# Last expert stage: 23 slots of 256 rows and 8 of 128 with a table of experts and first rows, in place of 31 slots of 256

## The chip, the cores and the metric

The kernel runs on one core of a Trainium2 chip. The metric is the device time of one execution in microseconds (us). Three runs of the kernel before stand at the start.

## What is computed

The input is x of shape 8 x 512 x 375; a hidden state h of 8 x 375 rows (3000) of 256 numbers goes through five layers, all in float32. The last one is this case's: a mixture of 8 experts, two for each row, and beside it a shared feed-forward that all rows pass through. Cut to that:

```python
def _L1_ffn_ref(hidden_states, gate_W, w1_e, w3_e, w2_e, w1_s, w3_s, w2_s):
    # D = 256, F = 1024, E = 8 experts, K = 2 of them for each row
    probs = softmax(flat @ gate_W.T)
    top_v, top_i = top_k(probs, K)
    gates = zeros((T, E)).at[arange(T)[:, None], top_i].set(top_v)
    g = silu(einsum('td,edf->etf', flat, w1_e))
    u = einsum('td,edf->etf', flat, w3_e)
    out_e = einsum('etf,efd->etd', g * u, w2_e)
    routed = einsum('te,etd->td', gates, out_e)
    shared = ...  # silu(x w1_s) * (x w3_s), times w2_s, over 8
    return 0.5 * shared + 0.5 * routed

h = tok(x); h = h + attn0(norm(h)); h = h + experts0(norm(h))
h = h + attn1(norm(h)); h = h + _L1_ffn_ref(norm(h), ...)
```

## The kernel before

One program is written out for five queues: TensorE (`pe`), VectorE (`v`, DVE in the profile), ScalarE (`act`, ACT), GpSimd (`pool`, POOL) and the DMA-issuing SP (`sp`). Each runs its own list in order and waits on semaphores by hand; eight barriers part the stages, and all queues meet at each. `Fori` is a hardware loop.

**The shared feed-forward with the routing (barrier 6 to 7).** TensorE runs `feed_forward(1, ...)`: six groups of 500 rows, two by two; each group has 8 units f, up products at L681 into four PSUM banks, and after two groups the down products at L694. ACT takes silu of a unit, DVE multiplies (L1484). Two units can be under way, since unit n waits for `hid1_ready` of unit n-2. Between these multiplications `experts` on DVE calls the routing of the last layer at fixed places: `below_maximum`, `softmax`, `rank_experts`, `choose`, and ahead of unit 1 of the second group `find_all`. That calls `find_rows` (L1431 to L1448: for each choice of each row its place among the rows sorted by expert) and `find_experts` (L1452 to L1464: for each slot its expert), halves the gates (L1640) and then counts up `routed`. Every operation there goes through `chain` (`Count`), which waits for the one before. `routed` releases POOL's 48 indirect transfers `send_rows` (L1149), which scatter the normed rows into `xs_dram` sorted by expert, and SP's first weights.

**The sorted rows.** Each expert's rows begin at a multiple of SR, and the rest of the last multiple is filled with empty rows whose number points nowhere (`xs_dram` is filled with them at the start). With SR = 256, 6000 choices and 8 experts there are at most (6000 + 8 x 255) // 256 = 31 such pieces, the slots. All 31 are run, whether they hold rows or not; slot n's rows begin at n x SR and `slot_expert[n]` names its expert.

**The last expert stage (barrier 7 to 8).** Slot n uses buffer n % 2 of everything. SP loads its rows (`slot_rows`, L490), reads its expert into a register (`value_load`, L479), loads w1 and w3, 2048 KB (L482, when the up products of slot n-2 are done), and w2, 1024 KB (L486, when the results of slot n-2 are done). TensorE's order is written out: `turn_rows(n+1)` (4 transposes of 128x128, L877), `slot_hidden(n, REST)` (units 2 to 7), `slot_hidden(n+1, FIRST)` (units 0 and 1), `slot_result(n)`. A unit is 4 products (w1 and w3, two chunks of 128 of the 256 inputs each) with 128x128 of the weights held and the slot's 256 rows moving (L889); a product in float32 is two MATMUL instructions in the profile. Both halves of a unit lie in one bank, bank f % 2; ACT takes silu (L1061), DVE multiplies (L1653, `shid_ready`), and TensorE waits for the multiplication of unit f-2 before unit f. `slot_result` has for each of the two tiles of 128 rows 8 products with the hidden rows held and w2's 256 columns moving (L899). ACT copies the results out (L1067), and POOL scatters them tile by tile into `ys_dram` (L1215), after it has copied the row numbers to `place` (L1210), for which it waits until the scatters of slot n-2 have landed. The loops run two slots a turn.

**Behind barrier 8** SP loads the results of both choices back (L519), DVE adds them with their gates (L1666), SP stores.

An earlier stage (barrier 4 to 5) runs the experts of layer 0 in slots of 128 rows in a loop of six, with other code (L764 to L787, ACT L1004, DVE L1511).

## Time and profile before

| | |
|---|---|
| runs, us | 2922.86, 2917.49, 2920.88; median 2920.88 |
| profiled execution | span 2925.8 us, 38476 instructions (the page gives no other time of it) |
| TensorE busy | 2214.4 us, 76% of the span |
| DVE, ACT, POOL busy | 1178.0, 688.3, 637.5 us |
| shared feed-forward, first up product to the last expert stage | 1923.4 to 2173.0 us |
| last expert stage on TensorE | 2176.9 to 2837.3 us |
| DMA | 226.60 MB, mean 77 GB/s |

The span runs from the first instruction to the last. PE in a row is TensorE's MATMUL instructions, PEld its weight loads, SPq SP's queue. Matmuls overlap, so the mean duration of one (380 ns at L889) is longer than the step from one to the next; in the chain of waits the pieces stand end to end, and a piece divided by its count is the step. L306 is the barrier. "issue" is time in which an engine waited for nothing that the profile shows. The granted clock is 1.00 at 2.4 GHz and 0.50 at 1.2 GHz.

### The profile page before, as it was taken

Reading aid. Unit: us, or ns where it says so; the run is one execution under the profiler, and the core shown is the slowest. Engines: PE = TensorE matmul, PEld = TensorE weight load, DVE = VectorE, ACT = ScalarE, POOL = GpSimd, SP = SyncE. Lnnn points to the kernel's source line nnn. Section 1 sums busy time; section 2 is a strip of 40 time slices with the busy share of each in tenths; the row PEclk is TensorE's granted clock in tenths of the full one; section 3 lists DMA queues with packets and bytes.
Section 4 is the critical chain, followed back from the end, with each engine's and each line's share of the span. In section 5 each row is a group of like instructions: output and inputs, shape, how many; then the busy total and the mean of one; then the engine's idle time right before and its main releaser. Section 6 shows DMA issues by size and latency. Waiting matters only on the chain.

```text
span 2925.8 us, 38476 instructions
## 1 busy us (share of the span) xinstructions
PE 2214.4 (76%) x10689; PEld 1729.8 (59%) x10690; DVE 1178.0 (40%) x3544; ACT 688.3 (24%) x1707; POOL 637.5 (22%) x849
## 2 busy tenths in 40 slices
PE   7000798999999998430788256789999999999970
PEld 6000576777777776420566134546668888888860
DVE  4000575777777776710344247841111111111112
ACT  1000233334334433100233134311111212112110
POOL 0000221222222221176444234316000101010100
PEclk9555899999999999575899677889999999999995
DMA  4745551000000000042344211113014444444413
GB/s 155 73 58 59 59 60 26 1 0 0 0 0 0 0 1 11 18 151 75 109 126 120 79 57 51 63 43 88 0 54 180 170 179 168 171 173 164 172 63 118
DMA packets 112896, 226.60 MB, mean 77 GB/s; under 512 B 22133, under 2 KB 92801, under 8 KB 104371
## 3 DMA queue, kind: packets, MB, share of 16 engines
q1 hardware_dynamic: 86176, 188.60, 24.0%
q0 software_dynamic: 26640, 37.13, 4.1%
q8 instruction: 27, 0.44, 0.1%
q14 instruction: 53, 0.43, 0.0%
HBM read 185.51 MB, written 66.49 MB: 86 GB/s over the span
## 4 chain that ended last, share of the span: by engine, by line
PE 39%; POOL 5%; DMA 5%; DVE 3%; issue 3%; SPq 2%; POOLq 1%; ACT 1%; PEldq 0%; PEld 0%; DVEq 0%; ACTq 0%
PE bank L889 15%; PE bank L899 7%; PE bank L681 5%; DMA arena<-expert_results 4%; PE bank L772 4%; POOL expert_rows L1149 3%; PE bank L694 3%; PE bank L787 1%; POOLq L306 1%; SPq L519 1%; ACT arena L1028 1%; PE bank L764 1%; SPq L460 1%; POOL arena L1181 1%; PE bank L554 1%
## 5 line engine op out<-in xcount | busy, mean ns | idle before, releaser
L585 PE MATMUL bank<-arena 128*125 128x384 f32 (+1 forms) x768 | 289.6, 501 | 238.3 <-POOL arena L1110 235.1
L889 PE MATMUL bank<-arena 128*128 128x256 f32 x1984 | 435.2, 380 | 0.8 <-issue 0.8
L889 PEld LDWEIGHTS bank<-arena 128*128 128x128 f32 x1984 | 375.7, 191 | 51.3 <-issue 1.2
L1653 DVE TENSOR_TENSOR arena<-bank,arena 128x256 f32<-128x256 f32 x248 | 105.4, 425 | 550.8 <-ACT arena L1061 550.8
L585 PEld LDWEIGHTS bank<-arena 128*125 128x125 f32 x768 | 132.0, 191 | 293.6 <-issue 241.7
L959 ACT ACTIVATE arena<-bank 125x125 f32<-125x125 f32 (+2 forms) x384 | 145.4, 379 | 478.8 <-PE bank L613 478.3
L622 PEld LDWEIGHTS bank<-arena 125*125 125x125 f32 x1536 | 223.4, 189 | 51.5 <-DVE normed L1334 8.5
L604 PE MATMUL bank<-arena 128*125 128x125 f32 (+2 forms) x768 | 228.4, 379 | 2.0 <-DVE arena L1318 1.6
L1116 POOL TENSOR_TENSOR arena<-arena 125x128 f32<-125x128 f32 x192 | 89.0, 463 | 630.3 <-DVE arena L1310 630.3
L899 PE MATMUL bank<-arena 128*128 128x256 f32 x992 | 219.2, 379 | 1.0 <-issue 1.0
L622 PE MATMUL bank<-arena 125*125 125x65 f32 (+1 forms) x1536 | 212.5, 261 | 6.5 <-DVE normed L1334 6.5
L899 PEld LDWEIGHTS bank<-arena 128*128 128x128 f32 x992 | 188.4, 190 | 26.9 <-issue 1.4
L1300 DVE TENSOR_TENSOR arena<-bank,normed 125x128 f32<-125x128 f32 (+1 forms) x192 | 56.0, 292 | 365.5 <-PE bank L585 364.0
L681 PE MATMUL bank<-normed_T,arena 128*128 (+1 forms) x432 | 188.1, 597 | 19.0 <-DVEq L306 17.3
L953 ACT ACTIVATE arena<-arena 125x125 f32<-125x125 f32 (+2 forms) x384 | 190.8, 497 | 14.7 <-DVE arena L1325 13.2
L1215 POOL DMA_INDIRECT expert_results<-arena,place x62 | 60.5, 976 | 597.3 <-ACT arena L1067 587.8
L1149 POOL DMA_INDIRECT expert_rows<-normed,row_of_choice x144 | 171.5, 1191 | 54.3 <-issue 52.1
L1325 DVE CUSTOM_DVE_ANT_0 arena<-bank,arena 125x125 f32<-125x125 f32 (+2 forms) x384 | 158.4, 413 | 34.1 <-issue 29.8
L1061 ACT ACTIVATE arena<-bank 128x256 f32<-128x256 f32 x248 | 95.0, 383 | 325.6 <-PE bank L889 325.6
L764 PE MATMUL bank<-ident,arena 128*128 128x128 f32 x218 | 44.1, 285 | 149.7 <-DMA arena<-expert_rows 131.8
L613 PE MATMUL bank<-ident,arena 125*125 125x125 f32 x768 | 152.0, 279 | 6.7 <-issue 5.4
L803 PE MATMUL bank<-normed_T,arena 128*128 128x375 f32 (+1 forms) x256 | 112.1, 594 | 59.4 <-ACT normed_T L932 34.3
(156 smaller groups left out, 3173.2 us busy)
## 6 DMA issues: line engine op xcount, KB each, us to landing
arena<-ffn_w_dram SPq DMA_DIRECT2D x31, 2048.0 KB, 7.8
arena<-ffn_w_dram SPq DMA_DIRECT2D x31, 1024.0 KB, 4.9
expert_rows<-empty_row_dram SPq DMA_DIRECT2D x1, 14006.5 KB, 252.8
arena<-expert_rows SPq DMA_DIRECT2D x109, 128.5 KB, 2.1
arena<-expert_results SPq DMA_DIRECT2D x32, 375.0 KB
expert_rows<-empty_row_dram SPq DMA_DIRECT2D x1, 7967.0 KB, 386.3
arena<-expert_rows SPq DMA_DIRECT2D x31, 257.0 KB, 3.2
arena<-ffn_w_dram SPq DMA_DIRECT2D x1, 6144.0 KB, 23.5
```

What stands on the lines that cost most here:

```text
L585: m = pe.matmul(bank[(w.par + t) % 2][0:P, 0:UW], xtb[:, c, t * P:(t + 1) * P], win[:, c, bass.ds(w.hp * UW, UW)], start=(c == 0), stop=(c ...
L604: pe.matmul(bank[4 + g % 2][0:P, 0:(qt + 1) * P], qT[:, w.par, h, qt * P:(qt + 1) * P], kT[:, w.par, 0:(qt + 1) * P], start=True, stop=Tru ...
L613: m = pe.transpose(bank[6][0:P, j * P:(j + 1) * P], pr[:, w.par, h, o:o + P], ident[0:P, 0:P])
L622: m = pe.matmul(bank[7][0:P, g * (HD + 1):(g + 1) * (HD + 1)], ptT[:, g % 2, j * P:(j + 1) * P], vv[:, bass.ds(w.hp, 1), j, h, :].rearrang ...
L681: m = pe.matmul(bank[bk + r][:, 0:GN], w(i, c, f), XT[:, c, bass.ds((2 * gg + j) * GN, GN)], start=(c == 0), stop=(c == DC - 1))
L772: m = pe.matmul(bank[2 + i % 2][0:SR0, 0:2 * F0].rearrange("p (w n) -> p w n", w=2), rowsT0[:, i % 2, c, :], w0[:, bass.ds(up_expert, 1), ...
L889: m = pe.matmul(bank[f % 2][:, q * SR:(q + 1) * SR], w(i, c, f), xsT[:, i, c, :], start=(c == 0), stop=(c == DC - 1))
L899: m = pe.matmul(bank[4 + 2 * i + a_][:, 0:D], shid[:, i, f, a_ * 128:(a_ + 1) * 128], w1_2(i, f), start=(f == 0), stop=(f == FC1 - 1))
L953: act.activation(pr[:, w.par, h, o:o + wd], sm[:, g % 2, 0:wd], ACT.Exp, bias=nmax[:, g % 2:g % 2 + 1], scale=-1.0).then_inc(s("exped"), 1)
L959: act.activation(ptT[:, g % 2, 0:wd], bank[6][0:P, 0:wd], ACT.Copy).then_inc(s("ptT_ready"), 1)
L1149: pool.indirect_dma_start(out=rows_dram, out_offset=bass.IndirectOffsetOnAxis(ap=places[:, k, t:t + 1], axis=0), in_=XN[:, t, :], in_offse ...
L1325: v.tensor_tensor_reduce(sm[:, g % 2, 0:wd], bank[4 + g % 2][0:P, 0:wd], mk[:, 3 * P - wd:3 * P], -SCALE, BIG, ALU.add, ALU.min, nmax[:, g ...
```

## The change

SR becomes 128: each expert's rows now begin at a multiple of 128, at most 54 such pieces (`UNITS`). A wide slot takes two pieces that follow each other in one expert, 256 rows; a narrow one takes one, 128 rows. There are WIDE = 6000 // 256 = 23 wide and E1 = 8 narrow slots, still 31, in a fixed order: in each turn of four three wide and one narrow, seven turns, then wide, wide, narrow (`wide(i)`). The loops of the last stage run four slots a turn on all five queues, with the number of tiles of each slot as a constant in the code. In a narrow slot the transposes, the moving rows of the up products, silu, multiplication, down products, copies, and scatters are of one tile. The weights of a slot are loaded as before.

Which expert a slot has, and at which row it begins, now comes from two tables, `slot_expert` and `slot_start`. `find_slots` on DVE makes them in place of the second half of `find_experts`: from the number of pieces of each expert it takes the pairs, hands pairs to the wide slots in order while there are any, and what is left, odd pieces and pairs over, to the narrow slots; a slot with nothing begins at the empty rows behind all pieces. SP reads a slot's first row with a second `value_load` ahead of its rows. POOL and TensorE count the results before a slot with `results_before`, as slots no longer have two tiles each. ACT's and DVE's loops in the stage change in the same way as TensorE's (left out below).

```diff
@@ -28,10 +28,15 @@
 GN = GT * P
 NG = TT // GT
 TOPK0, TOPK1 = 4, 2
-SR0, SR = 128, 256
+SR0, SR = 128, 128
 
 SLOTS0 = (TOPK0 * B * N + E0 * (SR0 - 1)) // SR0
-SLOTS = (TOPK1 * B * N + E1 * (SR - 1)) // SR
+UNITS = (TOPK1 * B * N + E1 * (SR - 1)) // SR
+WIDE = TOPK1 * B * N // (2 * SR)
+SLOTS = WIDE + E1
+TURN = 4
+WHOLE = SLOTS // TURN
+assert WIDE + E1 == TURN * WHOLE + 3 and WIDE == 3 * WHOLE + 2 and UNITS == 2 * WIDE + E1
 MOST0, MOST1 = -(-B * N // SR0), -(-B * N // SR)
 LAG = 5
 RING = 6
...
         dest = ctx.enter_context(nc.sbuf_tensor("dest", [P, TOPK0, TT], mybir.dt.int32))
         xs0_dram = nc.dram_tensor("expert_rows0", [SLOTS0 * SR0, RW], F32, kind="Internal").ap()
         ys0_dram = nc.dram_tensor("expert_results0", [TOPK0 * B * N, D], F32, kind="Internal").ap()
-        xs_dram = nc.dram_tensor("expert_rows", [SLOTS * SR, RW], F32, kind="Internal").ap()
+        xs_dram = nc.dram_tensor("expert_rows", [(UNITS + 2) * SR, RW], F32, kind="Internal").ap()
         ys_dram = nc.dram_tensor("expert_results", [TOPK1 * B * N, D], F32, kind="Internal").ap()
         g0w = sb("gate0_w", [128, DC, E0])
...
                 run(n // RING, n % RING)
+
+        def wide(i):
+
+            return i % TURN < 3 and i != SLOTS - 1
+
+        def results_before(m, i):
+
+            return (2 * TURN - 1) * m + 2 * i
+
...
 
-            def slot_rows(slot, i):
-                sp.dma_start(xs[:, i], xs_dram[bass.ds(slot * SR, SR), :].rearrange("(a p) n -> p a n", p=128))\
+            def slot_rows(slot, i, tiles):
+                first = sp.value_load(slot_start[0:1, bass.ds(slot, 1)], min_val=0, max_val=UNITS * SR)
+                sp.dma_start(xs[:, i, 0:tiles],
+                             xs_dram[bass.ds(first, tiles * SR), :].rearrange("(a p) n -> p a n", p=128))\
                     .then_inc(s(f"xs_ready{i}"), 16)
 
             sp.wait_ge(s("routed"), 1)
             slot_weights(0, 0, True)
             sp.wait_ge(s("rows_sent"), 16 * TOPK1 * TT)
             barrier(sp, 7)
-            slot_rows(0, 0)
-            slot_rows(1, 1)
+            slot_rows(0, 0, 2)
+            slot_rows(1, 1, 2)
             slot_weights(1, 1, True)
-            with sp.Fori(0, (SLOTS - 3) // 2) as ss_:
-                for i in range(2):
-                    slot = 2 * ss_ + (2 + i)
-                    sp.wait_ge(s("slot_turned"), slot - 1)
-                    sp.wait_ge(s("place_ready"), slot - 1)
-                    slot_rows(slot, i)
-                    slot_weights(slot, i)
-            sp.wait_ge(s("slot_turned"), SLOTS - 2)
-            sp.wait_ge(s("place_ready"), SLOTS - 2)
-            slot_rows(SLOTS - 1, 0)
-            slot_weights(SLOTS - 1, 0)
-            for i in range(2):
-                n = (SLOTS + 1 - i) // 2
-                for a_ in range(2):
-                    sp.wait_ge(s(f"y_sent{i}{a_}"), 16 * n)
+
+            def next_slot(slot, i, tiles):
+                sp.wait_ge(s("slot_turned"), slot - 1)
+                sp.wait_ge(s("place_ready"), slot - 1)
+                slot_rows(slot, i % 2, tiles)
+                slot_weights(slot, i % 2)
+
+            for i in (2, 3):
+                next_slot(i, i, 1 + wide(i))
+            with sp.Fori(1, WHOLE) as m:
...
 
-            def turn_rows(slot, i):
+            def turn_rows(slot, i, tiles):
                 pe.wait_ge(s(f"xs_ready{i}"), slot * 8 + (16 - 8 * i))
                 pe.wait_ge(s("xsT_ready"), slot + 1)
                 for c in range(DC):
-                    for a_ in range(2):
-                        m = pe.transpose(bank[2 + i][:, (2 * c + a_) * 128:(2 * c + a_ + 1) * 128],
+                    for a_ in range(tiles):
+                        m = pe.transpose(bank[2 + i][:, (tiles * c + a_) * 128:(tiles * c + a_ + 1) * 128],
                                          xs[:, i, a_, c * 128:(c + 1) * 128], ident[:, :])
                 m.then_inc(s("slot_turned"), 1)
 
-            def slot_hidden(slot, i, units):
+            def slot_hidden(slot, i, units, tiles):
+                rows = tiles * SR
                 if units[0] == 0:
                     pe.wait_ge(s(f"w13_ready{i}"), slot * 8 + (16 - 8 * i))
                     pe.wait_ge(s("xsT_ready"), slot + 3)
@@ -886,34 +910,39 @@
                     pe.wait_ge(s("shid_ready"), slot * FC1 + f + 1)
                     for q, w in enumerate((w1_1, w1_3)):
                         for c in range(DC):
-                            m = pe.matmul(bank[f % 2][:, q * SR:(q + 1) * SR], w(i, c, f), xsT[:, i, c, :],
+                            m = pe.matmul(bank[f % 2][:, q * rows:(q + 1) * rows], w(i, c, f), xsT[:, i, c, 0:rows],
                                           start=(c == 0), stop=(c == DC - 1))
                     m.then_inc(s("slot_up"), 1)
 
-            def slot_result(slot, i):
+            def slot_result(slot, i, tiles, results):
                 pe.wait_ge(s(f"w2_ready{i}"), slot * 8 + (16 - 8 * i))
                 pe.wait_ge(s("shid_ready"), (slot + 1) * FC1 + 2)
-                pe.wait_ge(s("ysb_ready"), 2 * slot + 2)
-                for a_ in range(2):
+                pe.wait_ge(s("ysb_ready"), results + 3)
+                for a_ in range(tiles):
                     for f in range(FC1):
                         m = pe.matmul(bank[4 + 2 * i + a_][:, 0:D], shid[:, i, f, a_ * 128:(a_ + 1) * 128], w1_2(i, f),
                                       start=(f == 0), stop=(f == FC1 - 1))
                 m.then_inc(s("slot_out"), 1)
 
 
-            turn_rows(0, 0)
-            slot_hidden(0, 0, FIRST)
...
+                if after:
+                    turn_rows(n + 1, (i + 1) % 2, after)
+                slot_hidden(n, i % 2, REST, tiles)
+                if after:
+                    slot_hidden(n + 1, (i + 1) % 2, FIRST, after)
+                slot_result(n, i % 2, tiles, results_before(m, i))
+
+            with pe.Fori(0, WHOLE) as m:
+                for i in range(TURN):
+                    run_slot(m, i, 1 + wide(i), 1 + wide((i + 1) % TURN))
+            run_slot(WHOLE, 0, 2, 2)
+            run_slot(WHOLE, 1, 2, 1)
+            run_slot(WHOLE, 2, 1, 0)
             barrier(pe, 8)
 
...
             send_rows(TOPK1, pos_k, xs_dram, "rows_sent", TOPK0)
             barrier(pool, 7)
 
-            def send_results(slot, i, first=False):
-
+            def send_results(m, k, tiles):
+
+                slot, i, results = TURN * m + k, k % 2, results_before(m, k)
+                first = isinstance(m, int) and m == 0 and k < 2
                 pool.wait_ge(s(f"xs_ready{i}"), slot * 8 + (16 - 8 * i))
                 if not first:
-                    for a_ in range(2):
-                        pool.wait_ge(s(f"y_sent{i}{a_}"), slot * 8 - 8 * i)
+                    pool.wait_ge(s(f"y_sent{i}0"), slot * 8 - 8 * i)
+                    pool.wait_ge(s(f"y_sent{i}1"), slot * 8 if i == 0 else 16 * m + (16 if k == 3 else 0))
                 pool.sem_inc(s("unused"), 1)
-                pool.tensor_copy(place[:, i, :], xs[:, i, :, D].bitcast(mybir.dt.uint32)).then_inc(s("place_ready"), 1)
+                pool.tensor_copy(place[:, i, 0:tiles], xs[:, i, 0:tiles, D].bitcast(mybir.dt.uint32))\
+                    .then_inc(s("place_ready"), 1)
                 pool.wait_ge(s("place_ready"), slot + 1)
...
+                def find_slots():
+
+                    units, paired, paired_end, wides, rest, rest_end, origin, spare = (
+                        R.pairs[:, j, :] for j in range(8))
+                    wide_no, narrow_no = slotno[0:1, 0:WIDE], slotno[0:1, 0:E1]
+                    chain(v.tensor_copy(units, R.nslots[0:1]))
+                    chain(v.tensor_reduce(paired, R.over[0:1, :, 1:R.most:2], AX.X, ALU.add))
+                    chain(v.tensor_tensor_scan(paired_end, ones_e[0:1], paired, 0.0, ALU.mult, ALU.add))
+
+                    chain(v.tensor_tensor(spare, paired_end, paired, ALU.subtract))
+                    chain(v.tensor_scalar(wides, spare, -1.0, float(WIDE), ALU.mult, ALU.add))
+                    chain(v.tensor_scalar(wides, wides, 0.0, None, ALU.max))
+                    chain(v.tensor_tensor(wides, wides, paired, ALU.min))
+                    chain(v.tensor_scalar(rest, wides, -2.0, None, ALU.mult))
+                    chain(v.tensor_tensor(rest, rest, units, ALU.add))
+                    chain(v.tensor_tensor_scan(rest_end, ones_e[0:1], rest, 0.0, ALU.mult, ALU.add))
+                    chain(v.tensor_scalar(R.base[0:1], R.base[0:1], 1.0 / R.rows, None, ALU.mult))
+
+                    chain(v.tensor_scalar(origin, spare, -2.0, None, ALU.mult))
+                    chain(v.tensor_tensor(origin, origin, R.base[0:1], ALU.add))
+
+                    chain(v.tensor_tensor(spare, rest, rest_end, ALU.subtract))
+                    chain(v.tensor_tensor(spare, spare, R.base[0:1], ALU.add))
+                    chain(v.tensor_scalar(wides, wides, 2.0, None, ALU.mult))
+                    chain(v.tensor_tensor(spare, spare, wides, ALU.add))
+                    experts, begin = R.expert, R.begin
+                    for number, end, origins, step, most, places in (
+                            (wide_no, paired_end, origin, 2.0, WIDE, [(k, 3) for k in range(3)]),
+                            (narrow_no, rest_end, spare, 1.0, E1, [(3, 1)])):
+                        ended, chosen = R.ended[:, 0:most], R.pick[:, 0:most]
+                        chain(v.tensor_tensor(ended, end.unsqueeze(1).to_broadcast([1, most, R.e]),
+                                              number.unsqueeze(2).to_broadcast([1, most, R.e]), ALU.is_le))
+                        chain(v.tensor_reduce(experts[:, 0:most], ended, AX.X, ALU.add))
+
+                        chain(v.tensor_scalar(chosen[:, :, 0:1], ended[:, :, 0:1], -1.0, 1.0, ALU.mult, ALU.add))
+                        chain(v.tensor_tensor(chosen[:, :, 1:R.e], ended[:, :, 0:R.e - 1], ended[:, :, 1:R.e],
+                                              ALU.subtract))
+                        chain(v.tensor_tensor(chosen, chosen, origins.unsqueeze(1).to_broadcast([1, most, R.e]),
+                                              ALU.mult))
+                        chain(v.tensor_reduce(begin[:, 0:most], chosen, AX.X, ALU.add))
+                        chain(v.scalar_tensor_tensor(begin[:, 0:most], number, step, begin[:, 0:most],
+                                                     ALU.mult, ALU.add))
+
+                        chain(v.tensor_scalar(ended[:, :, 0], experts[:, 0:most], float(R.e), None, ALU.is_lt))
+                        chain(v.tensor_scalar(begin[:, 0:most], begin[:, 0:most], float(UNITS), None, ALU.subtract))
+                        chain(v.tensor_tensor(begin[:, 0:most], begin[:, 0:most], ended[:, :, 0], ALU.mult))
+                        chain(v.tensor_scalar(begin[:, 0:most], begin[:, 0:most], float(UNITS), float(R.rows),
+                                              ALU.add, ALU.mult))
+                        chain(v.tensor_scalar(experts[:, 0:most], experts[:, 0:most], float(R.e - 1), None, ALU.min))
+
+                        for k, each_turn in places:
+                            n = len(range(k, SLOTS - 1, TURN))
+                            for table, found in ((R.experts, experts), (slot_start, begin)):
+                                chain(v.tensor_copy(table[:, k:SLOTS - 1:TURN],
+                                                    found[:, k % 3:k % 3 + each_turn * (n - 1) + 1:each_turn]))
+                        if most == E1:
+                            for table, found in ((R.experts, experts), (slot_start, begin)):
+                                chain(v.tensor_copy(table[:, SLOTS - 1:SLOTS], found[:, E1 - 1:E1]))
+
                 def find_experts():
+
+                    if k == 1:
+                        find_slots()
+                        return
 
                     chain(v.tensor_tensor(R.ended, R.end[0:1].unsqueeze(1).to_broadcast([1, R.slots, R.e]),
                                           slotno[0:1].unsqueeze(2).to_broadcast([1, R.slots, R.e]), ALU.is_le))
...
 
-            def slot_units(slot, i):
+            def slot_units(slot, i, tiles):
+                rows = tiles * SR
                 for f in range(FC1):
                     v.wait_ge(s("slot_silu"), slot * FC1 + f + 1)
-                    v.tensor_tensor(shid[:, i, f, :], bank[f % 2][:, SR:2 * SR], ssg[:, f % 2, :], ALU.mult)\
+                    v.tensor_tensor(shid[:, i, f, 0:rows], bank[f % 2][:, rows:2 * rows], ssg[:, f % 2, 0:rows], ALU.mult)\
                         .then_inc(s("shid_ready"), 1)
 
```

## Rows read from the trace of the kernel before

**Rows 1.** Page, part 2: granted TensorE clock in tenths, 40 slices of the span.
```profile
PEclk9555899999999999575899677889999999999995
```

**Rows 2.** Windows: length, busy us by engine (PE to POOL), clock, DMA share, GB/s.
```profile
1450.00:1500.00 50.00, 44.87 (x223) 33.84 (x222) 21.82 (x100) 16.27 (x49) 24.19 (x25) 1.00 0.41 124
...
1917.00:1925.00 8.00, 7.74 (x32) 6.90 (x32) 0.71 (x3) 1.76 (x3) 0.82 (x2) 0.50 0.04 9
...
2178.00:2842.00 664.00, 657.61 (x3096) 578.16 (x3096) 105.37 (x248) 130.87 (x341) 66.47 (x92) 1.00 0.45 163
```

**Rows 3.** Chain in order of time, last expert stage: start us, us, what.
```profile
2176.85 1.09 PE bank L877 x4
...
2178.73 5.34 PE bank L889 x16
...
2184.51 13.82 PE bank L889 x64
...
2198.32 6.91 PE bank L899 x32
...
2205.23 0.44 PE bank L877 x4
```

**Rows 4.** Groups by shape, whole run: busy us, mean ns, idle before.
```profile
L604 PE MATMUL bank<-arena 128*125 128x250 f32 x256 | 76.2, 379 | 0.0
...
L604 PE MATMUL bank<-arena 128*125 128x125 f32 x256 | 48.9, 272 | 2.0 <-DVE arena L1318 1.6 <-DVE arena L1325 0.4
...
L1061 ACT ACTIVATE arena<-bank 128x256 f32<-128x256 f32 x248 | 95.0, 383 | 325.6 <-PE bank L889 325.6
...
L1004 ACT ACTIVATE arena<-bank 128x128 f32<-128x128 f32 x109 | 30.3, 278 | 72.9 <-PE bank L772 72.9
...
L1653 DVE TENSOR_TENSOR arena<-bank,arena 128x256 f32<-128x256 f32 x248 | 105.4, 425 | 550.8 <-ACT arena L1061 550.8
...
L1511 DVE TENSOR_TENSOR arena<-bank,arena 128x128 f32<-128x128 f32 x109 | 31.8, 292 | 256.7 <-ACT arena L1004 256.7
```

**Rows 5.** Chain in order of time, shared feed-forward with the routing on DVE.
```profile
1923.42 30.08 PE bank L681 x64
...
1963.22 0.41 DVE arena L1452
...
1964.30 0.18 DVE slot_expert L1464
...
1964.50 0.20 DVE gate_of_choice L1640
...
1964.89 0.69 DVE arena L1484
...
2010.29 53.65 PE bank L681 x128
```

**Rows 6.** Timeline of TensorE there: start, us, what, idle before.
```profile
1965.63 1.94 PE L681 MATMUL bank<-normed_T,arena 128*128 128x500 f32 x4 [1.42 <-DVE arena L1484]
```

**Rows 7.** Waits of SP's queue: us in total, times, longest us.
```profile
SPq L482 <- PE bank L889: 176.1, 29, 15.6
...
SPq L490 <- DVEq L306: 127.3, 1, 127.3
```

**Rows 8.** Timeline of SP between the shared feed-forward and the first slot.
```profile
2173.96 0.90 SPq L490 DMA_DIRECT2D arena<-expert_rows  x2
...
2175.61 0.35 SPq L482 DMA_DIRECT2D arena<-ffn_w_dram  x1
```

**Rows 9.** DMA issues: count, KB each, median us from issue to landing.
```profile
arena<-ffn_w_dram SPq DMA_DIRECT2D x31, 2048.0 KB, 7.8
arena<-ffn_w_dram SPq DMA_DIRECT2D x31, 1024.0 KB, 4.9
```

**Rows 10.** Timeline of POOL at the end of the last expert stage.
```profile
2839.88 0.97 POOL L1215 DMA_INDIRECT expert_results<-arena,place  x1 [0.30 <-issue]
```

**Rows 11.** Chain in order of time, stage of the first experts .
```profile
1455.53 1.18 issue
```

117 lines of the change are left out of this document (63 added, 54 removed).

## The prediction

> **What bounds the kernel now.** I read the page's clock slices first, then the windows, then the chain of waits in order of time, then the groups by shape, and last what SP waits for. In the last quarter of the slices TensorE has its upper clock level [rows 1], and the window over the last expert stage shows it busy for 657.61 of 664 us at a granted clock of 1.00, with the DMA engines at 0.45 [rows 2]. In the chain every slot is the same three pieces: 64 instructions at L889 in 13.82 us (the 32 up products of 256 columns, two instructions each, 0.216 us per instruction), 32 at L899 in 6.91 us (the 16 down products) and 4 transposes in 0.44 us [rows 3]. That is 21.17 us, 31 times over, and no wait stands between the pieces. So this stage is worth what its TensorE instructions take, and nothing that ACT, DVE, POOL or the queues do in it costs anything as long as it stays covered.
>
> **Removed: half the columns of eight slots.** 31 slots stay, but 8 of them are one tile of 128 rows. The up products of such a slot remain 64 instructions, with 128 moving columns in place of 256. No row has exactly this product. The nearest are the scores product, whose mean is 379 ns at 250 columns and 272 ns at 125 [rows 4], 107 ns less for half the columns, so 0.216 becomes about 0.109 us; and the transposes, which move 128 columns with a fresh weight load each and stand 0.44 / 4 = 0.11 us apart [rows 3]. I take 0.109. The down products halve in number (L899 loops over tiles), 16 instructions at 0.216, and so do the transposes.
> Narrow slot: 64 x 0.109 + 16 x 0.216 + 2 x 0.11 = 6.98 + 3.46 + 0.22 = 10.66 us. Saved: 8 x (21.17 - 10.66) = 84.1 us.
>
> **Given back inside the narrow slots.** Up product, silu and multiplication share two PSUM banks, so unit f+2 waits for the multiplication of unit f. In a wide slot TensorE needs 1.73 us per unit and never sees that wait. At 128 columns the ring is: last matmul 0.272, silu of 128x128 0.278 (L1004), multiplication 0.292 (L1511) [rows 4], and three hand-overs of 0.04 to 0.05 us as between the end of the multiplication at L1484, 1964.89 + 0.69, and the TensorE instruction behind it at 1965.63 [rows 5, 6]: 0.97 us, and the first weight load, which then no longer runs ahead, makes it about 1.07. TensorE comes back to the bank 9 x 0.109 = 0.98 us after it issued that last matmul. It is short by 0.09 us, twice within the slot and once into the slot behind it. Going from a wide slot into a narrow one, the wide unit's ring is 0.38 + 0.383 (L1061) + 0.425 (L1653) [rows 4] plus the hand-overs and the weight load, 1.42 us, against 0.216 + 8 x 0.109 = 1.09: short by 0.33. Together 3 x 0.09 + 0.33 = 0.6 us per narrow slot, 4.7 us in all. Bounds: nothing, if the hand-overs pipeline better, and 8 us, if each of the eight units is short by 0.1 with the entry on top. I take +4.7.
>
> **Added: the table of experts and first rows.** `find_slots` replaces four chained DVE operations by 51. They run in `find_all`, ahead of the second unit of the second group in the shared feed-forward, and each waits for the one before. On this engine a step of 31 elements takes 0.20 us (L1464 to L1640), one of 248 elements 0.44 us (0.41 and the hand-over behind it) [rows 5], so about 0.17 us plus 1.07 ns per element. Counted from the diff: 17 steps over the experts (16 at 0.20, the reduction of 96 elements 0.27) 3.5 us; the wide slots' twelve (four of 184 elements at 0.37, one of 161 at 0.34, seven at 0.20) 3.2 us and six copies 1.2 us; the narrow slots' twelve (four of 64 at 0.24, one of 56 at 0.23, seven at 0.20) 2.6 us and four copies 0.8 us. Together 11.3 us. The four removed took 1.28 us (L1452 at 1963.22 to L1640 at 1964.50) [rows 5]; `over` grows from 96 to 192 elements, twice 0.1. Net +10.2 us.
> Nothing hides it. What is queued behind these steps on DVE is the multiplication of L1484, and TensorE already stands still for 1.42 us until that is done [rows 6]: it has run its two units ahead, the cover is used up. So all 10.2 us go on the path, and TensorE's gap becomes about 11.6 us.
> After such a gap the clock is down. When TensorE had waited 4.0 us ahead of the first slot, its next 16 up instructions took 5.34 us where 3.45 is the full rate, and the 4 transposes 1.09 where 0.44 is [rows 3]: 2.5 us lost. At the start of the shared stage 64 instructions of L681 took 30.08 us where the later 128 took 53.65 [rows 5]: 3.3 us lost, with a granted clock of 0.50 in the window just ahead [rows 2]. I take +3.0, with 0 and 6 as ends.
> The rest of what waits for the table is covered: `routed` releases POOL's 48 row transfers and the first weights later, but SP, having seen all those rows sent, then waits another 127.3 us for the barrier [rows 7].
>
> **Moved on SP.** A second register load stands in front of every transfer of rows. The two that stand together now end at 2174.86, and the weights' issue, which has a register load in front of it, follows at 2175.61 [rows 8]: 0.75 us. For slot 0 nothing hides it, TensorE is waiting for these rows: +0.75. For slot 1 twice that is hidden by slot 0's first two units. Later loads fall into SP's own wait for TensorE, 29 waits and 176.1 us in sum at L482 [rows 7]; without that cover they would cost 31 x 0.75 = 23 us. Weights: w1 and w3 of slot n go out when slot n-2's last up product is done and are wanted at slot n's first one. Tightest is a narrow slot n-1: its first two units 1.74, slot n-2's down products 6.91, transposes 0.44, the remaining units 5.23, together 14.3 us, against 7.8 us from issue to landing of those 2048 KB [rows 9]. Enough, by 6.5 us. On average a turn of four slots has 3 x 21.17 + 10.66 = 74.2 us for 4 x (7.8 + 4.9) = 50.8 us of transfers. No stall is added; what would be late next is these weights.
>
> **The end.** The last slot is narrow, so one result scatter falls away behind its down products, the second of two, 0.97 us and 0.30 ahead of it [rows 10]: -1.3 us. The initial fill of the row buffer shrinks by a tenth and was hidden. POOL, ACT and DVE get no new wait in the stage; all their narrow steps are shorter.
>
> **Sum.** -84.1 + 4.7 + 10.2 + 3.0 + 0.75 - 1.3 = -66.7 us. The sum is made on the profiled execution, whose page has no time but its span, 2925.8 us, 4.9 above the median of the runs; as it is a difference I take it off the median, 2920.9 - 66.7 = 2854 us. With every term at its favourable end (0, 10.2, 0) it is -74.5 us, 2846; with every term dear (8, 10.2 + a third for strided and broadcast operands, 6) it is -57.0, 2864.
>
> **The rivals.**
> 1. The narrow slot is not narrow in time: if something other than columns paced these 64 instructions (weight loads, or the two banks handing over one unit at a time), the up part would stay near 13.82 us, and a slot save only 21.17 - 13.82 - 3.46 - 0.22 = 3.67 us. Then -29.3 + 13.2 + 0.75 - 1.3 = -16.7 us, 2904. For it speaks that no 128-column product of this layout runs now; against it the transposes at 0.11 us, which load 128 weight columns each [rows 3]. Chance 0.05.
> 2. Turning the loop costs. TensorE's loop body grows from two slots to four, roughly 400 to 770 instructions, and is run 7 times. In the stage of 128-row slots the chain shows one issue gap of 1.18 us for each turn of its loop of six slots [rows 11]; at that price 7 x 1.18 = 8.3 us, 2862. Against it: the slots of the last stage follow each other in the chain without such a piece, though every second one ends a turn. Chance 0.05. The Trainium skill, page "Runtime: NRT & Kernel Launch", section "Instruction fetch mechanics", speaks against longer bodies: a taken branch to code outside the fetched window stalls. The same section gives TensorE room for 2048 instructions; by that the body fits and there is no loss, and the gapless chain of the present, shorter loop agrees, while no row here shows a longer one.
> 3. Slower: the clock. A narrow slot has waits that a wide one lacks. If these let TensorE fall to its lower level, 1.2 GHz, for the narrow slot and the one behind it, that is 10.66 + 21.17 = 31.8 us more, eight times, and the kernel ends near 3110. The point from which it decides is 66.7 x 2 / 8 = 16.7 us at the lower level for each narrow slot. Against it stands the stage of 128-row slots: busy only 44.87 of 50 us and yet granted 1.00 [rows 2], while my narrow slot is busy for 10.66 of 11.3. Chance 0.03. The Trainium skill, page "TensorE: Matmul & The Clock Gate", section "HAM oscillation — how this bites in real kernels", speaks for it: thin tiles wait more for each unit of work, lose the clock at each wait, and should be padded instead. This case's window of 1.00 on thin slots disagrees, and no row here shows the fp32 up product thin.
>
> **How the numbers follow.** Forecast 0.86, rivals 0.05, 0.05 and 0.03, and 0.01 for no effect at all. The range takes in the bounds of the terms, rival 2 and some microseconds for the spread of the runs: 2844 to 2870. This kernel's measurement can tell about 0.2%, 6 us, from no change. Faster 0.96, within 0.2% 0.01, slower 0.03.
>
> **What would show it.** In the profile after: L889's later form in two shapes, 1472 instructions of 256 columns and 512 of 128 at 0.109 us apart; eight slots of about 11 us in the chain, the rest at 21.2; a TensorE gap of 11 to 12 us ended by DVE in the shared stage with a granted clock below 1 behind it; no SP wait turned round, that is, TensorE never waiting for weights. Wrong it would be if the chain in the last stage showed DMA pieces, if the gaps ahead of narrow units were near a microsecond each, or if the table's steps ran well above 0.2 us.

## The result and the profile after

| | before | after |
|---|---|---|
| median of the runs, us | 2921.87 (2917.49 to 2923.03) | 2837.96 (2836.78 to 2838.48) |
| span of the profiled execution, us | 2925.8 | 2836.7 |
| instructions | 38476 | 38159 |

The ratio is 0.9712, with an interval of 0.9699 to 0.9726: 83.9 us less. The forecast was 66.7 us less, 2854 us, and 2844 was the low end of its range; the kernel is 16 us faster than forecast and 6 us faster than that end.

First the last expert stage. This is the chain of the profile after in order of time (start us, us, what), to be held against [rows 3]. L900, L913 and L923 are the lines that were L877, L889 and L899.

```profile
2168.62 1.09 PE bank L900 x4
...
2176.33 13.81 PE bank L913 x64
2190.14 6.91 PE bank L923 x32
...
2218.21 0.22 PE bank L900 x2
2218.43 11.25 PE bank L913 x56
2229.68 0.04 issue
2229.72 1.16 PE bank L913 x8
2230.88 6.91 PE bank L923 x32
2237.79 0.44 PE bank L900 x4
2238.23 9.00 PE bank L913 x64
2247.23 3.45 PE bank L923 x16
```

The wide slots are what they were. The piece at 2218.43 is the end of a wide slot, its 48 instructions, followed by the first 8 of the narrow slot's 16 that are run ahead; the second 8 stand at 2229.72, 1.16 us for 8. The piece at 2238.23 is the rest of the narrow slot, 48 instructions of 128 columns, and the first 16 of the wide slot behind it: 48 x 0.109 + 16 x 0.216 = 8.69 us, and it takes 9.00.

The groups by shape in this stage, as in [rows 4] (busy us, mean ns, idle before):

```profile
L913 PE MATMUL bank<-arena 128*128 128x256 f32 x1472 | 325.0, 381 | 0.8 <-issue 0.8
...
L913 PE MATMUL bank<-arena 128*128 128x128 f32 x512 | 62.9, 279 | 0.3
...
L1753 DVE TENSOR_TENSOR arena<-bank,arena 128x128 f32<-128x128 f32 x64 | 18.6, 291 | 98.4 <-ACT arena L1091 98.4
...
L1091 ACT ACTIVATE arena<-bank 128x128 f32<-128x128 f32 x64 | 17.7, 277 | 38.6 <-PE bank L913 38.6
```

1472 and 512 are the counts that the prediction named, and 291 and 277 ns are within 1 ns of the steps of the 128-row stage that it took them from. One window over the stage (length, busy us by engine from PE to POOL, clock, DMA share, GB/s), then what TensorE waited for from 2165 to 2760 us (us in total, times, longest):

```profile
2170.00:2750.00 580.00, 578.44 (x2952) 514.60 (x2952) 96.65 (x248) 120.33 (x332) 57.74 (x83) 1.00 0.52 184
```

```profile
PE bank L900 <- DMA arena<-expert_rows: 4.7, 1, 4.7
PE bank L913 <- issue: 0.8, 1, 0.8
PE bank L923 <- issue: 0.7, 1, 0.7
```

TensorE waits for a transfer once, for the first slot's rows. The stage is bound as it was, and shorter.

The table in the shared feed-forward: the timeline of TensorE there (start, us, what, idle before), to be held against [rows 6], and the end of the chain of DVE steps, against [rows 5].

```profile
1954.50 19.20 PE L704 MATMUL bank<-normed_T,arena 128*128 128x500 f32 x40 [11.49 <-DVE arena L1583]
```

```profile
1941.98 0.20 DVE row_of_choice L1488
...
1945.58 0.35 DVE arena L1520
...
1949.06 0.17 DVE slot_start L1543
...
1953.37 0.20 DVE gate_of_choice L1739
...
1953.76 0.69 DVE arena L1583
```

The 51 steps stand between 1942.2 and 1953.4, 11.2 us; TensorE's gap is 11.49 us, ended by DVE, and the 40 instructions behind it take 19.20 us, where the same 40 before took 17.03 (the chain of before at 1965.63). The granted clock says why: it is 0.56 in the first 5 us behind the gap and 1.00 in the rest (columns as in the window above), and in before it is 1.00 over all 40.

```profile
1954.50:1959.50 5.00, 5.00 (x7) 2.25 (x8) 0.53 (x1) 0.59 (x1) 3.95 (x4) 0.56 0.78 272
1959.50:1973.70 14.20, 14.20 (x35) 6.43 (x34) 2.71 (x4) 3.38 (x5) 11.46 (x10) 1.00 0.72 231
```

So far this is the prediction's picture. The surprise lies 1600 us earlier. I cut both spans at instructions of TensorE: the input products of the first attention (L585 before, L608 after), the first and last products of the second attention (L803, L826), the last up product of the shared feed-forward (L681, L704), the first transpose of the last expert stage. The rightmost column is a second pair of profiles, taken later on one chip (runs f1 and f2 below).

| stretch | before | after | difference | difference of f1 and f2 |
|---|---|---|---|---|
| start to the first attention's first input product | 304.5 | 299.1 | -5.4 | -1.0 |
| to its last input product | 821.4 | 810.6 | -10.8 | +1.9 |
| to the second attention's first product | 561.2 | 559.3 | -1.9 | -1.5 |
| to its last product | 205.1 | 202.6 | -2.5 | -1.7 |
| to the last up product, with the table | 252.4 | 264.1 | +11.7 | +10.1 |
| to the first transpose of the last stage | 32.3 | 32.9 | +0.6 | +0.8 |
| to the end | 748.9 | 668.1 | -80.8 | -81.3 |
| span | 2925.8 | 2836.7 | -89.1 | -72.7 |

From the attention's last input product on, 72.9 us are gained; ahead of it 16.2 us, where the prediction has no term at all. What runs there is the initial fill. SP's timeline (start, us, what), before:

```profile
81.70 2.45 SPq L422 DMA_DIRECT2D expert_rows<-empty_row_dram  x1
84.19 217.85 SPq L423 DMA_DIRECT2D expert_rows<-empty_row_dram  x1
```

The same after:

```profile
80.91 2.38 SPq L440 DMA_DIRECT2D expert_rows<-empty_row_dram  x1
83.33 213.26 SPq L441 DMA_DIRECT2D expert_rows<-empty_row_dram  x1
```

And the landings among the DMA issues after (KB, us from issue to landing); before has 252.8 us for the 14006.5 KB and 386.3 us for 7967.0 KB:

```profile
expert_rows<-empty_row_dram SPq DMA_DIRECT2D x1, 14006.5 KB, 248.1
expert_rows<-empty_row_dram SPq DMA_DIRECT2D x1, 7196.0 KB, 368.6
```

The first fill, for the stage of the first experts, is issued in 2.4 us; the issue of the second, the row buffer that the change shrinks, keeps SP for over 210 us, and SP reaches barrier 1 only then. The attention starts 2.5 us after it in both. And the second fill is still in flight for the first 166 and 153 us of the attention. Windows over that part, same columns as above, before:

```profile
346.00:396.00 50.00, 43.95 (x250) 34.93 (x250) 32.72 (x108) 16.97 (x43) 9.86 (x23) 0.93 0.17 60
396.00:446.00 50.00, 41.42 (x229) 32.37 (x228) 30.78 (x102) 14.97 (x39) 10.89 (x23) 0.92 0.77 60
446.00:496.00 50.00, 45.30 (x243) 36.26 (x243) 29.68 (x99) 17.10 (x44) 7.62 (x18) 0.88 0.19 29
496.00:546.00 50.00, 48.73 (x289) 38.55 (x287) 37.01 (x121) 18.79 (x49) 11.07 (x26) 1.00 0.00 1
```

The same after:

```profile
346.00:396.00 50.00, 50.00 (x272) 39.31 (x272) 34.20 (x113) 18.76 (x48) 9.87 (x23) 0.91 0.52 60
396.00:446.00 50.00, 43.07 (x245) 34.56 (x244) 30.93 (x103) 15.86 (x41) 10.23 (x22) 0.93 1.01 60
446.00:496.00 50.00, 50.00 (x298) 39.69 (x297) 38.19 (x126) 20.43 (x52) 10.41 (x24) 1.00 0.10 8
496.00:546.00 50.00, 48.87 (x289) 38.78 (x288) 37.80 (x126) 19.42 (x50) 13.68 (x30) 1.00 0.01 1
```

In these windows TensorE runs 229 to 272 instructions in 50 us while the fill moves its 60 GB/s, and 289 to 298 when it is over. (The loss is not even; see the double fill below.) The fill ends at 84.2 + 386.3 = 470.5 us before and at 451.9 after, and the window from 446 on is the one in which the two kernels differ most.

### The profile page after: what moved, and what is told of

Its sections match the earlier page's. It is cut to its first block, busy times and chain, and to the rows that moved or that the text cites. A ratio compares the mean times of both kernels' runs of the same rounds, so it can differ in the third digit from the quotient of the medians.

```text
span 2836.7 us, 38159 instructions
## 1 busy us (share of the span) xinstructions
PE 2128.8 (75%) x10545; PEld 1663.8 (59%) x10546; DVE 1176.9 (41%) x3591; ACT 678.2 (24%) x1699; POOL 629.9 (22%) x841
## 4 chain that ended last, share of the span: by engine, by line
PE 37%; POOL 5%; DMA 5%; DVE 3%; issue 3%; SPq 2%; ACT 1%; POOLq 1%; PEldq 0%; PEld 0%; DVEq 0%; ACTq 0%
PE bank L913 13%; PE bank L923 7%; PE bank L704 6%; DMA arena<-expert_results 4%; PE bank L795 4%; POOL expert_rows L1185 3%; PE bank L717 3%; PE bank L810 1%; POOLq L315 1%; SPq L542 1%; ACT arena L1057 1%; PE bank L787 1%; SPq L478 1%; POOL arena L1217 1%; PE bank L577 1%
## 5 line engine op out<-in xcount | busy, mean ns | idle before, releaser
L608 PE MATMUL bank<-arena 128*125 128x384 f32 (+1 forms) x768 | 289.2, 501 | 232.3 <-POOL arena L1146 229.7
L913 PE MATMUL bank<-arena 128*128 128x256 f32 (+1 forms) x1984 | 385.5, 355 | 1.1 <-issue 0.8
L913 PEld LDWEIGHTS bank<-arena 128*128 128x128 f32 x1984 | 339.3, 191 | 40.1 <-DVE arena L1753 1.8
L608 PEld LDWEIGHTS bank<-arena 128*125 128x125 f32 x768 | 131.8, 191 | 287.7 <-issue 236.0
L1753 DVE TENSOR_TENSOR arena<-bank,arena 128x256 f32<-128x256 f32 (+1 forms) x248 | 96.7, 390 | 484.7 <-ACT arena L1091 484.7
L704 PE MATMUL bank<-normed_T,arena 128*128 (+1 forms) x432 | 189.1, 599 | 29.1 <-DVEq L315 17.3
L923 PE MATMUL bank<-arena 128*128 128x256 f32 x864 | 191.6, 379 | 0.7 <-issue 0.7
L1185 POOL DMA_INDIRECT expert_rows<-normed,row_of_choice x144 | 171.4, 1191 | 54.2 <-issue 52.0
L923 PEld LDWEIGHTS bank<-arena 128*128 128x128 f32 x864 | 163.6, 190 | 22.6 <-issue 0.9
L1254 POOL DMA_INDIRECT expert_results<-arena,place x54 | 52.8, 977 | 524.8 <-ACT arena L1098 517.7
L704 PEld LDWEIGHTS bank<-normed_T,arena 128*128 128x128 f32 x432 | 84.4, 196 | 130.6 <-issue 99.2
L1091 ACT ACTIVATE arena<-bank 128x256 f32<-128x256 f32 (+1 forms) x248 | 88.2, 356 | 282.8 <-PE bank L913 282.8
## 6 DMA issues: line engine op xcount, KB each, us to landing
expert_rows<-empty_row_dram SPq DMA_DIRECT2D x1, 14006.5 KB, 248.1
```

Source lines behind the costliest of these rows:

```text
L608: m = pe.matmul(bank[(w.par + t) % 2][0:P, 0:UW], xtb[:, c, t * P:(t + 1) * P], win[:, c, bass.ds(w.hp * UW, UW)], start=(c == 0), stop=(c ...
L704: m = pe.matmul(bank[bk + r][:, 0:GN], w(i, c, f), XT[:, c, bass.ds((2 * gg + j) * GN, GN)], start=(c == 0), stop=(c == DC - 1))
L913: m = pe.matmul(bank[f % 2][:, q * rows:(q + 1) * rows], w(i, c, f), xsT[:, i, c, 0:rows], start=(c == 0), stop=(c == DC - 1))
L923: m = pe.matmul(bank[4 + 2 * i + a_][:, 0:D], shid[:, i, f, a_ * 128:(a_ + 1) * 128], w1_2(i, f), start=(f == 0), stop=(f == FC1 - 1))
L1185: pool.indirect_dma_start(out=rows_dram, out_offset=bass.IndirectOffsetOnAxis(ap=places[:, k, t:t + 1], axis=0), in_=XN[:, t, :], in_offse ...
```

## The experiments

Theory A: the prediction's terms hold, and what it left out is the initial fill, which holds back the attention's start and slows the attention while it is in flight. Theory B: the fill is hidden, as the prediction said, and the terms are mis-sized; then the 84 us would stand with the fill out of the way too. The medians of the kernel before lie between 2903 and 2922 us on the occasions of these runs, so every run is compared with the before or the after beside it.

**The length of the fill, alone.** The two directions: the changed kernel with the old length (its buffer grows with the fill), and the kernel before with 768 rows of its fill moved behind barrier 2 (POOL then waits for both parts).

```diff
-            sp.dma_start(xs_dram, empty_row.partition_broadcast((UNITS + 2) * SR))
+            sp.dma_start(xs_dram, empty_row.partition_broadcast((UNITS + 8) * SR))
```

```diff
-            sp.dma_start(xs_dram, empty_row.partition_broadcast(SLOTS * SR)).then_inc(s("slots_empty"), 16)
+            sp.dma_start(xs_dram[0:28 * SR], empty_row.partition_broadcast(28 * SR)).then_inc(s("slots_empty"), 16)
             barrier(sp, 1)
             barrier(sp, 2)
+            sp.dma_start(xs_dram[28 * SR:SLOTS * SR], empty_row.partition_broadcast(3 * SR)).then_inc(s("slots_empty"), 16)
```

> The changed kernel with the initial fill of expert_rows at its old length, 7936 rows in place of 7168; nothing else differs. Theory A (the part of the gain that the sum lacked comes from this shorter fill: SP is 213 us in issuing it and the first barrier waits for SP, and while it is in flight TensorE has idle times in the first attention units that the profile gives no cause for): the attention starts some 5 us later and meets one stall of about 7 us more, with smaller shifts behind; 2838 + 16 = 2854 us, within 2846 to 2860. Theory B (placement of code or buffers, or chance from run to run, made the early stages shorter): the time stays at 2838 us, and the attention starts near 299 us.

> The kernel before with the initial fill of expert_rows cut to its first 7168 rows; the other 768 rows are filled by a transfer of their own behind the second barrier, where SP waits for nothing else. Theory A (the length of the fill ahead of the first barrier): SP reaches the first barrier some 5 us earlier and one stall less follows, 2922 - 16 = 2906 us, within 2898 to 2914. Theory B (placement or chance): 2922 us.

Measured: 2832.0 us for the first and 2900.7 for the second, where the kernel before took 2904.3 beside them. The shorter fill gave the kernel before 3.6 us (ratio 0.9974 to 0.9995), not 16. And with the long fill the changed kernel was still 72.3 us faster. (As times e1 lies below theory A's 2846 to 2860 and e2 inside its 2898 to 2914, but the kernel before beside them ran at 2904.3, not at 2921.9.) So the length counts, but for a quarter of what theory A had given it. The first sign of why: SP's issue of the second fill took 205.78 us with the *long* fill in e1 and 210.17 us with the *short* one in e2. It doesn't follow the length.

**Both fills out of the way of barrier 1.** In both kernels the two fills are issued behind barrier 1 in place of ahead of it.

```diff
+            barrier(sp, 1)
             sp.dma_start(xs0_dram, empty_row.partition_broadcast(SLOTS0 * SR0)).then_inc(s("slots0_empty"), 16)
             sp.dma_start(xs_dram, empty_row.partition_broadcast((UNITS + 2) * SR)).then_inc(s("slots_empty"), 16)
-            barrier(sp, 1)
```

> The changed kernel with both initial fills issued behind SP's first barrier in place of ahead of it. Theory A (SP's issue of the fills holds the first barrier): the attention starts near 85 us in place of 299, 215 us earlier. The fills are then in flight for some 370 us of the attention in place of 155; at 8 us lost in each 50 us, as the windows from 296 to 446 us show against those behind, 34 us go back: 2838 - 215 + 34 = 2657 us, within 2620 to 2720. Theory B (the attention start waits for something else, loads or the layer ahead of it): 2838 us. Theory C (the start moves, but the attention crawls as long as the fills are in flight, so that all is given back): 2838 us too, but with the attention's first product near 85 us.

> The kernel before with both initial fills issued behind SP's first barrier. Theory A: attention near 85 us, 2922 - 218 + 34 = 2738 us, within 2700 to 2800; and as the fills' issue is off the path in both, the distance to the changed kernel with the same move is what the prediction's own terms gave, 67 us, plus at most one stall of 7: 65 to 75 us. Theory B (something other than the fill set the early difference): the distance stays at 84 us.

Measured: 2670.1 and 2740.9 us. The attention's first input product moves from about 300 us to 90.3 and 90.2: SP's issue held it for those 209 to 214 us. Between these two kernels the distance is 70.9 us, near the prediction's 66.7 and not near 84. Theory B falls, though less by this distance than by the table of stretches: with the fills in their old place later pairs are 74.0 and 75.8 us apart (below), so the move itself takes 3 to 5 us of it. The attention from its first to its last input product now takes 852.4 us in e3, where it took 810.6: with the fill in flight for all of its first 350 us it is 42 us slower, so about 167 of the 209 us of the earlier start are kept.

**The fill twice as long, and the base beside it.** The changed kernel again, with the old length, and with 14336 rows of which nobody reads the second half.

```diff
-            sp.dma_start(xs_dram, empty_row.partition_broadcast((UNITS + 2) * SR))
+            sp.dma_start(xs_dram, empty_row.partition_broadcast(2 * (UNITS + 2) * SR))
```

> The changed kernel itself, beside the next three on one chip, where its end is the base for each of them. Both theories: ratio to the kernel before 0.970 to 0.973, about 81 to 87 us less. In theory A (the initial fill of the row buffer holds back the attention and its instructions) the last expert stage and the table of it come to the 67 us of the prediction, the rest lies between the start and the end of the fill, before 400 us of the span. In theory B (the prediction's terms are mis-sized and the fill was hidden) the last expert stage alone would be some 84 us shorter.

> The changed kernel with the fill of the row buffer at its old length, 7936 rows in place of 7168. Theory A: 768 rows of 1028 bytes more, 0.79 MB, at the 57 to 63 GB/s of the fill 13 us more of it, of which SP's issue of it holds the attention back by some 5 us and the rest is paid as one or two stalls of 6 to 8 us in the attention: 5 to 16 us more than the changed kernel beside it. Theory B: the same time to within 3 us.

> The changed kernel with its fill of the row buffer twice as long, 14336 rows, the second half of which nobody reads. The fill grows by 7.37 MB, 117 to 129 us at 57 to 63 GB/s. Theory A: SP cannot finish issuing it until most of it has gone out, so barrier 1 and the attention's start move by nearly all of that: 110 to 145 us more than the changed kernel beside it. Theory B (hidden): 0 to 5 us more, as the rows are not wanted before 1950 us of the span.

Measured: 2835.6, 2838.1 and 2874.0 us, the kernel before 2911.4. The changed kernel is 75.8 us below it by the medians, where both theories had 81 to 87 (the ratio, 0.9728, is within their 0.970 to 0.973). 768 rows cost 2.5 us, not clear of the spread of the runs (2827.1 to 2838.2 and 2836.2 to 2842.2), and twice the fill 38.4 us. Theory A had said 5 to 16 and 110 to 145 us, B at most 3 and 5. By the double fill both were wrong, and the profile of the double fill says how: in SP's timeline the issue of e9's second fill takes

```profile
83.62 209.13 SPq L441 DMA_DIRECT2D expert_rows<-empty_row_dram  x1
```

where e7 has 211.72 us at 83.25. The instructions of L608 (duration ns of one, then first and last start in us) in e7:

```profile
L608 PE MATMUL bank<-arena x768: 485/487/972, 297.5 to 1107.6; 128*125 128x384 f32 x96, 128*125 x96
```

and in e9:

```profile
L608 PE MATMUL bank<-arena x768: 484/487/975, 295.2 to 1142.9; 128*125 128x384 f32 x96, 128*125 x96
```

The issue of a fill of twice the size takes no longer, and the attention starts as early. What holds SP is the *first* fill: the issue of the second ends when the first is about 31 us from its landing (83.25 + 211.72 = 295.0 against 80.8 + 245.7 = 326.5 us in e7, 292.8 against 323.8 in e9). The price is paid in the attention alone: 847.7 us in place of 810.1, 37.6 us, for a fill that ends 115.5 us later (449.2 and 564.6 us): 0.33 us for each microsecond, as an average. By that rate 768 rows, 13 us of fill, cost 4 us. So theory A becomes A1: the first fill alone holds the start, and a fill in flight costs the attention 0.2 (from e3) to 0.33 us for each of its microseconds.

That rate hides how the time is lost. In e9 one window in the middle of the fill runs at full speed, 298 instructions beside 60 GB/s, and 16 of the 37.6 us are lost at a single place: the 15th of DVE's 64 reciprocals of the attention, here in e9 and then in e7, where the fill is over by then (start, us, what, idle before):

```profile
346.00:396.00 50.00, 50.00 (x298) 39.84 (x298) 38.82 (x128) 19.83 (x52) 11.36 (x27) 1.00 0.37 60
```

```profile
554.14 0.20 DVE L1371 RECIPROCAL arena<-bank 125x6 f32<-125x6 f32 x1 [18.65 <-issue]
```

```profile
527.12 0.19 DVE L1371 RECIPROCAL arena<-bank 125x6 f32<-125x6 f32 x1 [2.63 <-issue]
```

DVE idles 18.6 to 19.3 us ahead of it in every profile whose fill is still in flight there (e3, e5, e6, e9, e10, f4; in kernels made from before it is L1331) and 2.6 to 2.8 us in those whose fill has landed. So much of a fill's price depends on which such places it covers, and a rate taken from two kernels need not hold for a third.

**The order of the fills.** A1 says that the small one should go first. Nothing else is changed:

```diff
-            sp.dma_start(xs0_dram, empty_row.partition_broadcast(SLOTS0 * SR0)).then_inc(s("slots0_empty"), 16)
             sp.dma_start(xs_dram, empty_row.partition_broadcast((UNITS + 2) * SR)).then_inc(s("slots_empty"), 16)
+            sp.dma_start(xs0_dram, empty_row.partition_broadcast(SLOTS0 * SR0)).then_inc(s("slots0_empty"), 16)
```

> The changed kernel with its two initial fills in the other order: the 7168 rows for the last stage first, the 13952 rows for the stage of the first experts second. The sum of bytes is the same. Theory A1 (SP's issue of the second fill stands until the first has nearly gone out, so the first one alone holds barrier 1; and while a fill is in flight the attention loses 0.2 to 0.32 us for each us): the issue ends about 31 us ahead of the first fill's landing, at about 175 us in place of 295, the attention starts some 118 us earlier, and loses 24 to 38 us more under the longer flight: 80 to 94 us less than the changed kernel, about 2745 to 2760. Rival (both fills together hold the start): within 5 us of the changed kernel.

> The kernel before with its two initial fills in the other order, to stand against the changed kernel with the same order (2744.6 us). Theory A1: now the 7936 rows go first, so SP's issue of the second fill stands until they have nearly gone out, about 104 us in place of the 91 of the changed kernel; the attention starts 13 us later than there and the end of the last fill is 13 us later too. So 70 + 13 = 83 us more than the changed kernel with its fills swapped, about 2828. If the length held nothing: 70 to 75 us more, 2815 to 2820.

Measured: 2744.6 us for the changed kernel (2835.6 without the swap, on the same chip on another occasion) and 2829.4 for the kernel before (2903.2 without it beside it). SP's second issue in the first kernel, and then in the second:

```profile
83.69 91.12 SPq L441 DMA_DIRECT2D expert_rows<-empty_row_dram  x1
```

```profile
83.51 103.88 SPq L423 DMA_DIRECT2D expert_rows<-empty_row_dram  x1
```

Their first input products, L608 and L585:

```profile
L608 PE MATMUL bank<-arena x768: 484/487/972, 177.3 to 1017.5; 128*125 128x384 f32 x96, 128*125 x96
```

```profile
L585 PE MATMUL bank<-arena x768: 484/486/1003, 189.9 to 1030.1; 128*125 128x384 f32 x96, 128*125 x96
```

Both came out as A1 said. In the changed kernel the attention starts 120 us earlier than in e7 and takes 30 us more; SP's issue again ends 30 us ahead of the first fill's landing (174.8 against 81.27 + 124.0 = 205.3 us). And where the fill of the row buffer goes first, its tenth does hold the start: 103.88 against 91.12 us of issue, 189.9 against 177.3 us of start. The two swapped kernels, each on its own chip, are 84.8 us apart, 14 more than the two with the fills behind barrier 1.

**The table, spread.** The prediction gave all of the table to the path because its cover was used up where it stood. Here the search of rows and the table are cut into seven parts, ahead of units 1 to 7 of the second group in place of all ahead of unit 1.

```diff
-                    {(0, 0): below_maximum, (0, 1): softmax, (0, 3): rank_experts, (0, 5): choose, (1, 1): find_all})
+                    {(0, 0): below_maximum, (0, 1): softmax, (0, 3): rank_experts, (0, 5): choose, **{(1, f): part_of_table for f in range(1, 7)},
+                     (1, 7): rest_of_table})
```

> The changed kernel with the 51 steps of the table (and the search of rows ahead of them) in seven parts, one ahead of the multiplication of each of the units 1 to 7 of the shared feed-forward's second group, in place of all ahead of unit 1. Theory of the prediction (nothing hid the table where it stood): the gap of 11.5 us on TensorE and the slow clock behind it, 2.2 us, go, as each part is about 2 us and a unit takes 3.5 us on TensorE: 10 to 14 us less than the changed kernel beside it. Rival: each part makes its own multiplication late, and seven small gaps take the place of the one: 0 to 5 us less.

Measured: 2820.5 us, 15.1 less than the changed kernel beside it. TensorE's timeline shows the gap gone:

```profile
1928.45 26.99 PE L704 MATMUL bank<-normed_T,arena 128*128 128x500 f32 x64
1955.28 27.79 PE L717 MATMUL bank<-arena 128*125 128x256 f32 x128
```

64 instructions in one stretch at 0.42 us, with no idle time before either group. The table's added 10.1 us of gap, the 1.42 us that were there before and the 2.2 us of slow clock make 13.7 of the 15.1. From the second attention's last product to the last up product e4 takes 250.3 us, where e7 takes 264.1 and before 252.4.

**Both edits, and a third.** e5 has the fills behind barrier 1 and the spread table. e11 has also the fill of the last stage's rows behind barrier 3, when the attention is over.

```diff
             barrier(sp, 3)
             sp.dma_start(w0, ffn0_w[0:E0].rearrange("e p n -> p e n")).then_inc(s("w0_ready"), 16)
+            sp.dma_start(xs_dram, empty_row.partition_broadcast((UNITS + 2) * SR)).then_inc(s("slots_empty"), 16)
```

> The changed kernel with both fills issued behind barrier 1 and the table in seven parts, two edits tried singly before. If they are independent: 2670 less 15, about 2655 (2648 to 2662). Rival: the 15 us of the table come back as a wait elsewhere, then 2665 to 2675.

> As the run with both edits, but the fill of the rows for the last stage stands behind barrier 3, when the attention is over. Theory A1 (each us of a fill in flight costs the attention 0.2 to 0.32 us): the fill is 114 us shorter in flight during the attention, 23 to 36 us less than the run with both edits, about 2620 to 2632. Rival: that fill then costs the stage of the first experts as much, 2650 to 2660.

Measured: 2655.2 us, as expected, and 2697.3, which neither theory had. In e11 the attention did become faster, 818.0 us in place of 854.5, the 36 us that A1 gave at its upper end. (Held against e7 the rate fails: 228 us beside a fill in place of 152, and only 7.9 us more, 0.10 for each. e11's fill has landed when the reciprocal above is reached.) But the fill then ran beside POOL's scatter of the rows for the first experts. The same window of e5 and then of e11:

```profile
1090.00:1140.00 50.00, 0.00 (x0) 0.00 (x0) 0.60 (x2) 0.00 (x0) 32.70 (x30) 0.54 0.26 71
```

```profile
1090.00:1140.00 50.00, 0.00 (x0) 0.00 (x0) 0.00 (x0) 0.00 (x0) 15.01 (x13) 0.50 1.01 90
```

13 operations of POOL in 50 us in place of 30, and the slowest of the scatters (L1185) lands after 36.5 us where e5 has 10.1. The other engines wait for them, and the first experts' first transposes come at 1258.4 us in place of 1220.6, though the attention had ended 36 us earlier. A transfer that is moved away from one stage is not yet out of the way. e5 is the fastest kernel of the study: 0.9138 of the kernel before (0.9122 to 0.9154), and 6% faster than the changed kernel on the same chip on another occasion (2655.2 against 2835.6 us).

**How much of the 83.9 us belongs to the executions.** The kernel before and the changed one once more, each with a profile (e0 on the chip of e7, f1 to f4 on another).

> The kernel before itself, for a second profile of it. Theory A1 (what the fills cost changes from one execution to the next, and the first profile of before was a dear one): SP's issue of the second fill takes 205 to 214 us where the first profile had 217.85, the attention from its first to its last input product 812 to 818 us where it had 821.4, and the last expert stage the same 660.5 us. Theory A2 (the kernel before pays more there always): 216 to 219 and 820 to 822 us again.

> The kernel before, profiled on the same chip as the next two. Theory A1 (how fast the fills go changes between executions): from the attention's last input product to the end 1797 us again, give or take 2, and all of the spread between its profiles (1125.9 and 1097.0 so far) ahead of that point.

> The changed kernel on the same chip. From the attention's last input product to the end 1727 us, 70 less than before. Theory A1: the difference of the medians is 70 plus 2 to 6 for the fill's length, 72 to 77 us, with the rest of the 83.9 due to the chip of that measurement. Theory A2 (the changed program gains more ahead of the attention, whatever the chip): 80 to 87 us.

> The changed kernel with its fill of the last stage's rows at the old 7936 rows, on the same chip. 13 us longer in flight at 0.2 to 0.32 us of the attention for each: 2.5 to 4 us more than the changed kernel beside it (2.5 was measured). If the length counted for nothing: the same to within 1 us; if it held the start: 13 us more.

Measured: e0 2901.5 us, and f1 2903.1, f2 2829.2, f3 2832.5. So the change brings 74.0 us there (ratio 0.9744, 0.9728 to 0.9761), in the expected 72 to 77, and the fill's old length takes 3.3 back, in the expected 2.5 to 4, though the runs of the two overlap (2824.7 to 2833.3 and 2828.0 to 2837.9). From the attention's last input product to the end the profiles of the kernel before need 1799.9, 1797.3 and 1797.1 us, those of the changed kernel 1727.0, 1728.8 and 1723.5. The spread lies ahead of that point. The input products of the kernel before in its first profile, and then in f1:

```profile
L585 PE MATMUL bank<-arena x768: 484/486/1002, 304.5 to 1125.9; 128*125 128x384 f32 x96, 128*125 x96
```

```profile
L585 PE MATMUL bank<-arena x768: 484/486/973, 293.5 to 1103.0; 128*125 128x384 f32 x96, 128*125 x96
```

They are 23 us apart at the attention's end. In e0 it ends at 1097.0. SP's issue of the second fill took 217.85, 207.79 and 201.99 us in the three. (e0 went further than A1 had said: 201.99 us of issue against 205 to 214, and 808.8 us of attention against 812 to 818.) The changed kernel, in its first profile, e7 and f2, ends its attention at 1109.7, 1107.6 and 1103.9.

## Why the prediction was wrong

Point by point, by its own steps:

- **Half the columns of eight slots: -84.1, and the ring: +4.7.** Right. From the first transpose to the end the profiles differ by 80.8 and 81.3 us; the prediction's terms for that stretch are -84.1 + 4.7 - 1.3 = -80.7. The narrow slot's stalls are where it put them: 1.16 us for the second unit in place of 0.87, with 0.04 of issue, 0.33 us at the entry, and 9.00 - 8.69 = 0.31 us within and behind: 0.64 us for a slot where 0.6 was forecast.
- **The table: +10.2, and the clock behind it: +3.0.** Right in kind, one term a little dear. 11.2 us for the steps against 11.3, a gap of 11.49 us against 11.6, and 19.20 - 17.03 = 2.2 us lost to the clock against 3.0. The stretch shows +11.7 and +10.1 us against 13.2; over all profiles with the table in this place it is 11.6 (252.1 to 252.5 us in six of the kernel before, 262.6 to 264.7 in nine of the changed one). That nothing hid it is shown by the run with the spread table, which gives it all back.
- **SP's second register load: +0.75.** The stretch ahead of the first slot shows +0.6 and +0.8. That the others are hidden is shown by the list of waits above: one wait for rows, none for weights.
- **Rival 1 (the narrow slot is not narrow)** falls with 48 instructions of 128 columns at about 0.11 us each. **Rival 2 (the loop's turn)** falls: the chain has no piece of issue from one turn to the next, only 0.04 us inside each narrow slot, 0.8 at the first slot, as before had, and 0.74 at the last, where before had 0.98. The Trainium skill, page "Runtime: NRT & Kernel Launch", section "Instruction fetch mechanics", gives TensorE room for 2048 instructions, and the run of four slots a turn without a gap agrees. **Rival 3 (the clock)** falls: 1.00 over the window with all eight narrow slots. The Trainium skill, page "TensorE: Matmul & The Clock Gate", section "HAM oscillation — how this bites in real kernels", would pad thin tiles, for a kernel in which each tile waits for its data longer than it computes. Here that condition is not met: TensorE is busy for 578.44 of 580 us and waits for a transfer once, and the thin slots keep the clock at 1.00 without padding.
- **The step that failed** is the sentence "The initial fill of the row buffer shrinks by a tenth and was hidden." It was not hidden. Its end was read off (nobody wants those rows before the scatter of the last stage), and not what it does while it is in flight. Two things of it were in the profile: SP's 217.85 us at the second issue with barrier 1 behind it, and an attention that runs slower until the fill has landed. What the shorter fill is worth is 3.6 us in the kernel before (1.5 to 7.6 by the interval), and 2.5 and 3.3 us in the changed one, which agree with it but are not clear of their spread one by one. That term was missing, about -3 us. By itself it would not have taken the time out of the range.
- **A second omission, small.** The stretches from the attention's last input product to the second attention's last product are 4.4 and 3.2 us shorter, without a term. About 2 us of that are there in all profiles: the second attention takes 203.2 to 205.3 us in six of the kernel before and 200.9 to 203.8 in twelve of the changed one, whatever their fills, while the stretch ahead of it comes out alike (559.8 and 559.5 us on average, e11 left out). No run was made on that; its cause is open.
- **The rest belongs to the executions compared.** With the terms as averages over those profiles (-80.9 from the first transpose on, +11.6 and +0.7, -1.8 for the second attention and -3 for the fill) the change is worth about 73 us; by the medians it was 75.8 and 74.0 on two later occasions. Both would have been inside the stated range, whose end of 2844 is 76.9 us below 2920.9. That the time fell outside it is thus for the most part the occasion. In the result the change was worth 83.9 us, since the kernel before ran 10 to 19 us slower there than on the others (2921.9 against 2903 to 2911; one and the same chip gave 2911.4 and 2903.1 on two occasions). By the profiles that time lies ahead of the attention's end: its start 11 us later than in f1 and the attention itself 821.4 us in place of 809.5. The later start goes with a slower first fill, which landed after 252.8 us where f1 has 241.2. Of the 12 us more in the attention 4.6 are one wait of TensorE without a releaser, at L642: 6.1 us in the first profile, 1.5 in f1 and 0.6 in e0. Where the rest went, and why the fill goes slower on some occasions, was not settled.

Against the two later differences the sum is short by 7 to 9 us: 3 for the fill, 2 for the second attention, 1.6 for the table and its clock, the rest within the spread of the runs; against the first one by 17, of which some 8 to 10 go with that occasion.

Open is also how a fill slows the attention, which moves hardly any data of its own (0 or 1 GB/s once the fill is over). The gaps of TensorE and DVE there have no releaser in the trace ("issue"), and the longest comes at a fixed instruction. The profile lists two DMA queues for instructions (0.44 and 0.43 MB), so instructions that arrive late beside the fill are a candidate; it was not tested.

## What to carry to other kernels

A transfer whose result is wanted late is not hidden for that reason: look at what its issue holds on its queue (here a barrier, for over 200 us), and at whether the stages beside it run slower until it lands, and at which instructions. Of two long transfers on one queue the second one's issue waits for the first, so put the short one first, or both behind the barrier; then see which scatter or load they meet in their new place. And work on a side engine costs its full length at the one place where its cover has been used up; cut into parts of one unit's cover it costs nothing.

## What the hardware showed that I had not expected

- The first fill's issue took 2.4 us for 13952 rows of 1028 bytes; the next one kept SP until the first was 30 to 33 us from landing, for 201.99 to 217.85 us, whatever its own length (7168, 7936 or 14336 rows). With 7168 or 7936 rows ahead it was 91.12 or 103.88 us.
- These fills moved 59 to 63 GB/s (windows of before, e3 and e9), while the last expert stage moves 184 GB/s of weights and rows without harm. Beside a fill the attention loses 0.10 to 0.33 us for each microsecond by the pair compared, in single stalls and not evenly: one DVE instruction waits 18.6 to 19.3 us in place of 2.7. A scatter by POOL does 13 operations in the time of 30.
- A chain of small DVE operations that each wait for the one before goes at 0.2 us a step (51 of them, of at most 184 elements, in 11.2 us, 0.22 on average); the rule that the prediction took from two of them gave 11.3.
- 11.5 us of waiting cost TensorE 2.2 us of clock in the 40 instructions behind it (a granted clock of 0.56 for 5 us), not more than 4.0 us of waiting had cost before the first slot (2.5).
